# Expert tiles taken two by two through turn, up product and down product in a fused attention and mixture-of-experts kernel

## What was changed

A step now takes up to two tiles: both down products, then both up products, then two tiles to turn, in three steps of a frame. Rows are asked for behind down products instead of behind turns, up to four tiles ahead of the last one done (five in the tail) instead of two (three) ahead of the last one turned. The ORDER of all five engines is another one; those of TensorE and ACT are shown.

```diff
     "PE": (
-        "A27 V1 C6 C7 E0 C8 A28 XT0 XT1 W3 XA0-1 C9 RT C10 E1 A29 S0 XA1-1 C11 E2 W4 A30 E3 W5 C12 C13 RK E4 "
-        "A31 E5 W6 C14 C15 MT1 DS1+1 E6 A0 A1 E7 A2 W7 A3 S1 A4 C16 E8 A5 Q0-1 A6 C17 S2 C18 A7 S3 C19 E9 A8 "
-        "W8 A9 C20 W9 A10 Q1-1 A11 C21 S4 C22 C23 W10 OT0 C24 E10 C25 E11 W11 A12 S5 A13 C26 S6 A14 W12 OT1 "
-        "C27 A15 S7 C28 A16-1 Q2-1 C29 W13 C30 C31 E12 E13 A17-1 A18-1 MT0 W14 W15 OT2 A19-1 OT3-1 E14 A20-1 "
-        "AT0-1 AT1-1 A21-1 E15 C0-1 WO0-1 A22-1 WO1-1 C1-1 Q3-1 C2-1 C3-1 W0-1 A23-1 DS0 C4-1 W1-1 C5-1 A24-1 "
-        "V0-1 A25-1 A26-1 W2-1").split(),
+        "A25 A26 E0 A27 V1 C6 C7 W2 XT0 C8 XT1 A28 W3 XA0-1 RT C9 C10 E1 S0 C11 A29 E2 W4 A30 E3 W5 E4 C12 "
+        "A31 RK E5 DS1+1 C13 C14 MT1 E6 C15 A0 W6 A1 W7 A2 E7 A3 A4 XA1-1 S1 C16 A5 E8 Q0-1 A6 C17 S2 C18 S3 "
+        "A7 C19 W8 A8 C20 E9 W9 A9 A10 Q1-1 C21 S4 S5 C22 A11 E10 W10 C23 A12 OT0 E11 A13 C24 S6 OT1 C25 W11 "
+        "C26 A14 S7 C27 A15 W12 C28 OT2 C29 W13 C30 A16-1 Q2-1 MT0 A17-1 C31 E12 W14 A18-1 A19-1 W15 E13 "
+        "OT3-1 A20-1 A21-1 AT0-1 AT1-1 E14 A22-1 E15 WO0-1 WO1-1 C0-1 C1-1 Q3-1 C2-1 A23-1 DS0 C3-1 C4-1 W0-1 "
+        "V0-1 C5-1 A24-1 W1-1").split(),
     "ACT": (
-        "WO1 C1 C2 C3 LNO2 C4 DS0+1 C5 LNC2 C6 C7 E0 C8 XT0 XA0-1 C9 GX C10 E1 G0 XA1-1 S0 C11 E2 E3 C12 C13 "
-        "E4 E5 C14 C15 DS1+1 E6 E7 C16 E8 C17 G1 C18 S2 C19 E9 C20 C21 S4 C22 C23 C24 C25 E10 E11 G2 C26 S6 "
-        "C27 C28 C29 C30 C31 E12 E13 G3 LNF2 E14 AT0-1 AT1-1 E15 C0-1 WO0-1").split(),
+        "WO0 WO1 C0 C1 C2 LNO2 C3 C4 C5 DS0+1 LNC2 E0 C6 C7 XT0 C8 G0 XA0-1 GX C9 C10 E1 S0 C11 E2 E3 E4 C12 "
+        "E5 C13 C14 C15 DS1+1 E6 G1 E7 XA1-1 C16 E8 C17 C18 S2 C19 C20 E9 C21 S4 C22 E10 C23 E11 C24 C25 S6 "
+        "C26 G2 C27 C28 C29 C30 LNF2 C31 E12 G3 E13 AT0-1 AT1-1 E14 E15").split(),
...
@@ tile_stream
-        for _ in range(SLOTS_LATE if at >= LATE_FROM else SLOTS_EARLY):
-            if upped:
-                t = upped.pop()
+        for _ in range((SLOTS_LATE if at >= LATE_FROM else SLOTS_EARLY) // 2):
+            for t in upped:
                 tiles[at].append(f"ED{t}")
...
-            if turned:
-                upped.append(turned.pop())
-                tiles[at].append(f"EU{upped[-1]}")
-            if nxt < NTILES and at >= HI[TILE_GROUP[nxt]] + AVAILABLE:
+            upped, turned = turned, []
+            tiles[at] += [f"EU{t}" for t in upped]
+            while len(turned) < 2 and nxt < NTILES and at >= HI[TILE_GROUP[nxt]] + AVAILABLE:
                 turned.append(nxt)
                 tiles[at].append(f"EX{nxt}")
                 nxt += 1
-            elif not upped and not turned:
+            if not upped and not turned:
                 break
@@ tile_loads
-        if item[:2] == "EX":
-            seen_x = number(item) + 1
-        elif item[:2] == "ED":
-            seen_w = number(item) + 1
+        if item[:2] == "ED":
+            seen_x = seen_w = number(item) + 1
...
-        while asked_x < min(NTILES, seen_x + (3 if asked_x >= LATE_TILES else 2)) and HI[TILE_GROUP[asked_x]] <= ready:
+        while asked_x < min(NTILES, seen_x + (5 if asked_x >= LATE_TILES else 4)) and HI[TILE_GROUP[asked_x]] <= ready:
```

More of the change, by code:

```diff
@@ L84 @@
     "SP": (
-        "CL LNC2 E0 REP0 E1 E2 E3 E4 E5 MT1 E6 LNF1 E7 XA1-1 XR-1 E8 DS1+1 E9 REP1 E10 E11 E12 MT0 E13 PF "
-        "LNF2 E14 E15").split(),
+        "CL REP0 E0 E1 E2 E3 LNF1 LNC2 E4 MT1 E5 E6 E7 REP1 E8 E9 E10 XA1-1 E11 DS1+1 XR-1 MT0 E12 E13 E14 "
+        "E15 LNF2 PF").split(),
     "PE": (
[5 rows of a table removed]
-        "V0-1 A25-1 A26-1 W2-1").split(),
[5 rows of a table added]
+        "V0-1 C5-1 A24-1 W1-1").split(),
     "ACT": (
-        "WO1 C1 C2 C3 LNO2 C4 DS0+1 C5 LNC2 C6 C7 E0 C8 XT0 XA0-1 C9 GX C10 E1 G0 XA1-1 S0 C11 E2 E3 C12 C13 "
-        "E4 E5 C14 C15 DS1+1 E6 E7 C16 E8 C17 G1 C18 S2 C19 E9 C20 C21 S4 C22 C23 C24 C25 E10 E11 G2 C26 S6 "
-        "C27 C28 C29 C30 C31 E12 E13 G3 LNF2 E14 AT0-1 AT1-1 E15 C0-1 WO0-1").split(),
+        "WO0 WO1 C0 C1 C2 LNO2 C3 C4 C5 DS0+1 LNC2 E0 C6 C7 XT0 C8 G0 XA0-1 GX C9 C10 E1 S0 C11 E2 E3 E4 C12 "
+        "E5 C13 C14 C15 DS1+1 E6 G1 E7 XA1-1 C16 E8 C17 C18 S2 C19 C20 E9 C21 S4 C22 E10 C23 E11 C24 C25 S6 "
+        "C26 G2 C27 C28 C29 C30 LNF2 C31 E12 G3 E13 AT0-1 AT1-1 E14 E15").split(),
     "POOL": (
-        "LNA1-1 LNO1 LNO2 LNC1 GY0 XL E0 GY1 RA2 E1 CU E2 RA3 GY2 E3 E4 RC2 E5 GY3 E6 E7 SC0 RC3 SH0 E8 RA0-1 "
-        "E9 SC1 E10 SH1 RC0-1 LNF1 RA1-1 SH2 SC2 E11 RC1-1 E12 E13 SH3 SC3 E14 LNF2 E15").split(),
+        "LNO1 LNO2 E0 LNC1 LNA1-1 XL RA2 GY0 E1 GY1 CU E2 RA3 E3 GY2 GY3 RC2 E4 RC3 E5 SH0 E6 RA0-1 RC0-1 E7 "
+        "E8 SH1 E9 SC0 E10 E11 RA1-1 SH2 RC1-1 LNF1 SC1 LNF2 SH3 E12 SC2 E13 SC3 E14 E15").split(),
     "DVE": (
[3 rows of a table removed]
-        "A18-1 OT2 OT3-1 E14 A19-1 A20-1 AT0-1 AT1-1 A21-1 E15").split(),
[3 rows of a table added]
+        "A18-1 A19-1 OT3-1 E13 A20-1 GK1 AT0-1 AT1-1 E14 A21-1 E15").split(),
 }
```

## The program it belongs to

```python
x = x + _layernorm(attn(_layernorm(x)))        # 16 heads of 16, rope, softmax
x = x + _layernorm(ffn(_layernorm(x)))
# ffn, routed part: 8 experts, top 2
s = sigmoid(xf @ router_w.T)
_, topk_idx = top_k(s + router_bias, 2)
comb = ...                                     # normalised gates of the two, 0 elsewhere
h = gelu(einsum('nd,edh->neh', xf, ew1), approximate=False)
y = einsum('neh,ehd->ned', h, ew2)
routed_out = einsum('ned,ne->nd', y, comb)
# ffn, shared part
shared_out = silu(xf @ sw1) * (xf @ sw3) @ sw2
```

## Where the time went without the edit

| | before |
|---|---|
| median of 3 runs | 3342.3 us |
| profiled execution, its own time | 3343.66 us |
| span of its profile | 3341.8 us |
| PE busy | 2939.4 us (88%) |
| DVE busy | 2630.6 us (79%) |
| ACT busy | 2333.7 us (70%) |
| POOL busy | 1930.8 us (58%) |
| mean granted TensorE clock | 0.959 |

### Profiler output for the unedited kernel

How to read it: one execution, slowest core, us unless ns; L and a number is a source line. 1 busy time by engine, 2 the same in 40 slices (tenths; PEclk the granted TensorE clock), 3 DMA queues, 4 the chain that set the end, 5 groups by cost and what they waited for, 6 DMA issues and landing times.

```text
span 3341.8 us, 63162 instructions
## 1 busy us (share of the span) xinstructions
PE 2939.4 (88%) x21952; PEld 1439.1 (43%) x21952; DVE 2630.6 (79%) x5343; ACT 2333.7 (70%) x3058; POOL 1930.8 (58%) x2088
## 2 busy tenths in 40 slices
PE   3788888999999998999899999999999999998560
PEld 1223334454444444444444444444444444444450
DVE  6798898888888897889888897889878897773233
ACT  0455556887778877887778877887778777887351
POOL 4143344545556666666666667666566756656525
PEclk7899999999999999999999999999999999998795
DMA  3123224334446556455555556455555655445784
GB/s 106 33 80 107 68 70 137 107 108 128 127 119 164 141 143 181 138 130 153 154 144 143 155 149 174 124 144 147 152 153 139 165 149 148 125 146 149 232 269 161
DMA packets 225244, 464.79 MB, mean 139 GB/s; under 512 B 35488, under 2 KB 111136, under 8 KB 223904
## 3 DMA queue, kind: packets, MB, share of 16 engines
q1 hardware_dynamic: 180960, 386.13, 39.2%
q0 software_dynamic: 42240, 67.27, 9.2%
q10 hardware_dynamic: 1728, 7.35, 0.6%
HBM read 270.42 MB, written 155.66 MB: 127 GB/s over the span
## 4 chain that ended last, share of the span: by engine, by line
PE 52%; DVE 25%; issue 6%; POOL 6%; ACT 5%; DMA 3%; SPq 2%; DVEq 0%; POOLq 0%; ACTq 0%
PE psum L770 26%; PE psum L854 9%; DVE negm L1635 8%; PE psum L827 6%; PE psum L841 5%; PE psum L809 3%; POOL x L1181 2%; DVE xin L1533 2%; DVE st L1290 2%; PE psum L942 1%; DMA ys<-yt 1%; POOL rstd L1163 1%; ACT probs L1097 1%; DVE vaug L1516 1%; DVE rope L1558 1%
## 5 line engine op out<-in xcount | busy, mean ns | idle before, releaser
L1635 DVE TENSOR_REDUCE negm<-psum 128x2 f32<-128x1024 f32 x1024 | 1232.4, 1220 | 276.6 <-PE psum L827 262.3
L1097 ACT ACTIVATE probs<-psum 128x1024 f32<-128x1024 f32 x1024 | 1024.8, 1024 | 464.4 <-PE psum L841 458.3
L854 PE MATMUL psum<-probs,vaug 128*32 128x512 f32 x4096 | 550.5, 614 | 2.7 <-ACT probs L1097 2.6
L827 PE MATMUL psum<-kS,qS 48*128 48x512 f16 x2048 | 394.6, 392 | 80.5 <-DVE negm L1635 60.0
L841 PE MATMUL psum<-qS,kS 50*128 50x512 f16 x2048 | 374.0, 386 | 47.1 <-DVE negm L1635 34.3
L1237 POOL DMA_INDIRECT xs<-xr,slots x256 | 255.7, 999 | 170.9 <-DVE xr L1578 119.3
L1163 POOL TENSOR_TENSOR rstd<-veps,minus_half 128x4 f32<-128x4 f32 x128 | 133.4, 1042 | 355.1 <-DVE veps L1297 354.9
L1269 POOL DMA_INDIRECT shd<-ys,places x184 | 287.8, 1564 | 81.3 <-issue 43.4
L1203 POOL CAST eh_h<-gel 128x512 f16<-128x512 f32 x161 | 99.3, 617 | 368.3 <-ACT gel L1076 367.0
L827 PEld LDWEIGHTS psum<-kS,qS 48*128 48x128 f16 x2048 | 94.8, 93 | 450.9 <-DVE negm L1635 193.5
L770 PE MATMUL psum<-xT,wbuf 128*128 128x256 f16 x1932 | 245.3, 278 | 17.2 <-DVE mrows L1597 16.2
(11 more groups left out here) (213 smaller groups left out, 6207.8 us busy)
## 6 DMA issues: line engine op xcount, KB each, us to landing
wbuf<-wexp SPq DMA_DIRECT2D x161, 512.0 KB
ys<-yt SPq DMA_DIRECT2D x184, 256.0 KB, 2.9
xt<-xs SPq DMA_DIRECT2D x161, 257.0 KB
xs<-xs SPq DMA_DIRECT2D x64, 257.0 KB, 3.6
xin<-x_dram SPq DMA_DIRECT2D x32, 512.0 KB, 5.9
qS<-rot_h SPq DMA_DIRECT2D x256, 64.0 KB
kS<-rot_h SPq DMA_DIRECT2D x256, 64.0 KB
x<-x_dram SPq DMA_DIRECT2D x32, 512.0 KB, 7.9
```

Source lines behind the costliest of these rows:

```text
L827: last = mm(pair(("A", seq, n))[:, u * L:(u + 1) * L], qS[rows_of, unit, j, qt * P:(qt + 1) * P], kS[rows_of, unit, j, :], start=True, sto ...
L854: last = mm(pv[32 * j:32 * j + 32, :], vaug[:, s.n % 2, kt, 4 * g + j, :], probs[:, n % 2, j, :], start=(kt == 0), stop=(kt == 3))
L1097: A(flat(probs[:, n % 2, 2 * p:2 * p + 2, :]), pair(("C", s.n, m)), ACT.Exp, scale=SM).then_inc(exp_done, 1)
L1635: V.tensor_reduce(negm[:, qt, :, j], pair(("A", seq, n)).rearrange("p (a b) -> p a b", b=L), axis=AX.X, op=ALU.max, negate=True).then_inc( ...
```

## On the chip

The edit cost 0.57% of the run time.

The changed kernel takes 3364.24 us (median of 4 runs, 3361.45 to 3369.45) against 3343.37 us before: a ratio of 1.0057, 95% interval 1.0043 to 1.0071, so about 19 us slower. The time lies in the range that was given, on the other side of the forecast.

What follows compares the result with a forecast made beforehand. The prediction took TensorE to set the pace in the middle and summed 3342 - 14 (middle) + 4 (tail) = 3332 us, 8 in 10 between 3285 and 3375; faster by over 0.2% 0.49, within 0.2% 0.19, slower 0.32.

Steps and rivals of the forecast that it cites:

- I expect few stalls: Rows and weights asked for about four places before use instead of six or seven; loads expected to cause few stalls.
- the 6.0 us in which 512 KB land: Landing time of a 512 KB load, set against 10 to 20 us between the places; rows land in 3.9 us.
- 68.2: TensorE's idle us between 1000 and 2500 us, the most the change can win there; some 109 us over the 2400 us middle.
- the other side: Rival: closer loads queue behind stores on one queue, 2 us late once per sequence, about 3390 us; slower overall given 0.32.
- 14 us of gain in the middle: In the middle, fewer gelu table loads on ACT bring awaited exponentials sooner; an eighth of TensorE's idle time, 14 us.
- The 4 us for the tail: Three finished products of the last middle group slip into the tail, where TensorE is no longer full; estimated cost 4 us.

## Review

### Why the prediction was wrong

**The main cause.** The change is slower by 0.57% because the weights for the second up product of a pair are asked for too late, behind the rows' request. Pairing leaves 7.9 to 9.1 us between the down product that frees their buffer and the up product that needs them, where the kernel before left 22.4 us or more; and the change puts the request for rows, which used to hang on the turns, in front of the request for weights. TensorE waited 18.5 us for weights, in 19 waits between 600 and 3000 us, against none before. With the weights asked for ahead of the rows in the middle, and nothing else altered, these waits are 0.3 us and the kernel takes 3343.94 us, 0.9997 of before (0.9988 to 1.0006), instead of 1.0057.

**The step that failed** is "I expect few stalls", which put the cost of the later requests at nothing. The prediction set the 6.0 us in which 512 KB land against 10 to 20 us between the places of the down product and of the up product on TensorE. At the 19 waits these places were only 7.9 to 9.1 us apart, and what counts is the time from the request to the use. In the longest wait of the middle the buffer was free at 1128.75 us and TensorE wanted it filled at 1137.84: 9.1 us. Of these SyncE spent 5.7 before it asked, on earlier words of its list, the wait for ScalarE, the store and the rows' request, so 3.4 us were left, and the load landed 5.7 us after its request. At all 19, SyncE asked 3.8 to 5.7 us after the buffer was free and the load took 4.5 to 5.7 us. Most of the waits were about 1 us (18.5 us over 19).

**Two readings behind that step were off.** The 6.0 us belong to the loads of the last group's weights, into other buffers and in the tail (probs<-wexp, 23 loads; there are 184 tiles in all, and 161 is their number without the last group's). The middle's loads are the rows wbuf<-wexp, for which the page gave no landing; the 4.5 to 5.7 us above are near enough that this did no harm. And TensorE's busy time in the three windows before adds up to 1431.5 us and not 1431.8, which leaves 68.5 us idle and not 68.2; nothing hangs on it.

**The mechanism stood there as the other side:** loads that queue behind the stores and come 2 us late once a sequence, 3390 us. It was right in kind; its size was about 1 us, and fewer than one a sequence, 18.5 us in all between 600 and 3000 us and not 54. Nor was it the store that mattered most: with the store left in front and only rows and weights exchanged, 0.4 us of waits for weights were left. It should have weighed more than the gain it was set against: the prediction had both requests in sight and did not put them in SyncE's order.

**Whether a wait cost more than its length is open.** Three kernels have the waits for weights gone, with 0.3 or 0.4 us left of the 18.5. The stretch between the first and the last of the router's reductions, one instruction for each sequence (2891.2 us in the changed kernel) is 15.8 us shorter where weights go first of all (2875.4), 20.7 where rows and weights change places (2870.5) and 24.9 where they do so in the middle alone (2866.3), though waits for rows of 6.9 to 10.8 us came in their place. These are single executions, the last of them the fastest of its 12, and executions of that kernel lie between 3334.09 and 3349.61 us. The clock does not explain the loss: behind the 2.30 us wait the granted clock was 0.51 for some 3.4 us, but behind the other 18 it stayed at 1.00, and the three kernels without the waits have a mean granted clock of 0.946 to 0.953, like the changed kernel (0.948 to 0.950) and not like the kernel before (0.950 to 0.960).

**The saving on ScalarE was right, its worth not shown.** Table loads for gelu fell from 136 to 103 and those back to the exponential from 134 to 101; ScalarE's busy time fell by 65.0 us. The prediction counted 14 us of gain in the middle for it. With the weights in time, the stretch between the router reductions is 2.4, 7.3 and 11.5 us shorter than the 2877.8 us before in the three kernels above, in one execution each; but the best of them as a whole, over 12 executions, is as fast as before (0.9997) and not 10 us faster, as the forecast would have it without stalls. So some gain in the middle is likely, its size is not known, and whether the table loads or the rearranged lists bring it was not separated.

**The 4 us for the tail did not appear:** 268.5 us behind the last router reduction, 268.8 before.

**The new word lists were not looked at as a cost.** They bring waits of their own: between 600 and 3000 us, 29.6 us for exponentials (ahead of transposed scores) and 16.1 us for vaug, VectorE's copy of v, where before there were 1.9 and none. The kernel before with the new lists and single tiles has the same two, 29.6 and 14.6, so they belong to the lists. They replace other waits (29.1 us for GpSimd's xr in the same stretch before, none after), and the kernel that differs from the change only in its requests is as fast as before, so they do not explain the loss. Lists and dealing cannot be judged apart: pairs under the old lists took 1.026 of before, single tiles under the new lists 1.1127.

**Not settled:** the first router reduction came at 199.9 us and not at 195.2, 4.7 us of the 17.8 us between the two profiles. The seven other kernels that were profiled have it between 198.4 and 200.9 us, also the two that work through the old lists (pairs, and the kernel before with weights first: 199.4 and 200.3), so the early one is likely an accident of one execution; it was not followed up.

### What to carry to other kernels

When tiles are grouped, follow each load from the event that frees its buffer through the issuing queue's own order to the first use, and take the distance from the request, not from the places of the work on the compute engine. Where several requests hang on one event, put the one with the least slack first, separately for each phase: here weights ahead of rows was right in the middle, but elsewhere it was the worse order: made everywhere, the exchange left the kernel at 1.0027 of before with a tail of 277.2 us; made in the middle alone, with the old order in the tail and at the start of each group, at 0.9997 with a tail of 267.4. Lists fitted to one way of dealing the work are no fair test of another: here either half of the change without the other was slower than both kernels.

### What the runs showed of the hardware

A wait of 2.30 us in a stretch where TensorE was otherwise fully busy was followed, 1.2 us after its end, by some 3.4 us at 0.51 of the clock; none of the 18 other waits for weights between 600 and 3000 us (0.37 to 1.84 us) was, within 5 us. On SyncE's queue the requests behind one event went out one after another: in the changed kernel the rows' load started 1.1 to 2.1 us after the store, and the weights' load 1.1 to 1.8 us after that (149 places), where the load of weights itself took 4.5 to 5.7 us to land. A switch of ScalarE's table between two activations cost its 1.28 us and next to nothing more: in the kernel after, the tile scaling that starts at 1133.40 and lasts 0.84 us is followed by the load at 1134.26 and the gelu at 1135.55. In 188 of that kernel's 205 loads, too, the next activation starts 1.31 us after the one before has ended.

```profile
1133.40 0.84 ACT L1082 ACTIVATE yt<-psum,xt 128x256 f32<-128x256 f32 x2 [1.11 <-PE psum L766]
1134.26 1.28 ACT L1072 ACT_TABLE_LOAD   x1
1135.55 0.60 ACT L1072 ACTIVATE gel<-psum 128x512 f32<-128x512 f32 x1
```

The Trainium skill's page "ScalarE: Activation LUTs", section "What ACT_TABLE_LOAD costs", gives 1283 ns for the load, which this trace has too, and about 2.66 us with a drain, which it does not have here: from the end of the scaling at 1134.24 to the gelu's start are 1.31 us.
